# Two graph layers on one core: the first step's attended tiles are projected in groups of two and three

## The chip, the cores and the metric

The kernel runs on one NeuronCore of a Trainium2 chip. The metric is the time of one execution in microseconds (us) of the device; lower is better. A core has TensorE (matmuls and transposes, writing to PSUM), VectorE, ScalarE and GpSimd, and SyncE, which here issues all transfers between HBM and SBUF. Each engine works through its own list of instructions in order; semaphores tie the lists together.

## The reference

N = 1354 nodes with D = 512 features. Only the first step of the first layer matters for the change.

```python
h = relu(layernorm(x))
R = (adj + I) / rowsum(adj + I)
Z, Xf, Xa = 0, h, h
for s in range(2):                       # D_ATTN = 64
    logits = (Xa @ W1) @ W2 @ (Xa @ W3).T
    A = softmax of the largest logits of each row, as many as
        hold 0.9 of the row's probability (sorted, cumulated)
    Xf = R @ Xf
    Xa = A @ Xa
    Z += Xf @ U1[s] + Xa @ U2[s]
x = x + layernorm(h + Z) * gamma + beta
# second layer: 1e-8 * ones @ normalized((adj + adj.T) / 2 + I), times relu(layernorm(x)), added
```

## The kernel before, in words

The nodes are cut in NT = 11 tiles of P = 128 rows; the last has 74. Wherever a product needs more accuracy than one fp32r matmul gives, both operands are kept as a high part and a low part (value minus high part), and three matmuls are accumulated (`PASSES`: high by high, high by low, low by high). ScalarE writes the high part and VectorE the low part, always in this order.

The stage of the change is the loop `for i in range(NT)` on TensorE in which the chosen weights of step one, E, are multiplied with h to give the attended tiles Xa of step two. An iteration i of it does, in this order:

- `panel_of_weights(NT + i + 1)`: 11 transposes of the next tile's weights into a wide PSUM tile (L1544). ScalarE copies it to PAN (L782) and VectorE subtracts (L1062).
- `turn_product(2 * NT + i - 1, i - 1)`: 4 transposes (L1462) of the attended tile i - 1, which ScalarE had read from ACC[0] with its row scale (`product_out`, L796). They go to ACC[1]. ScalarE writes the high part of the turned tile to TR (`t_high_part`, L708), VectorE the low part (`t_low_part`, L1033), and SyncE stores both to xat_d in HBM (L450), since the product with U2 needs them later.
- `graph_product(i, ...)`: 33 matmuls of 512 columns (L1563) into ACC[0].
- `join_flags(i + 3)`: a tiny matmul (L1521) that joins the flags "this row needs more rounds" of tile i + 3 over the partitions. It waits for VectorE's L1062 of this iteration, since it writes in the same PSUM tile.
- `project(i - 1, ...)`: queries and keys of tile i - 1. The moving operand is the turned tile in TR (128 columns), the stationary one the weights in PAN: 3 passes by 4 blocks of 128 features, for queries and for keys, so 24 matmuls of 128 columns (L1475) into ACC[1]. ScalarE copies both to Q and to the keys in XB (`qk_high_part`, L716 and L717), VectorE subtracts (`qk_low_part`, L1040 and L1041).

ACC[1] has one user at a time: the next `turn_product` waits for `qk_low` of the projection before it.

VectorE's order in the same iteration is `weigh(0, i + 2)` (reads the joined flag at L1241, then E minus the values not taken, L1268), `qk_low_part(i - 2)`, `choose(0, i + 3)` (L1224, L1203 to L1211, L1231), `t_low_part`, `panel_low_part(NT + i + 1)`. `choose` and `join_flags` stop when i + 3 reaches NT, so the iterations i = 8 to 10 have little work on VectorE. Iteration 0 turns and projects nothing; iteration 1 turns tile 0 and projects it at its end.

After the loop tile 10 is turned and projected, and the logits of step two start (`logits(1, i)`, L1532), which need all queries and keys. Exponentials, the search for thresholds, the product with U2 and so on stand behind them.

XB holds U1 in its first 8192 columns up to the last `g_tile`, which ends ahead of iteration 0; then these columns are idle until the second half of step two.

In the first pass of the program the queries and keys of h itself are projected in batches of up to four tiles (`project_batch`, L1493; 512, 512 and 330 columns), with copies at L698 and L699 and subtractions at L1004 and L1006.

Of the kernel before, what the change touches and what calls it, by code (L numbers as in the profile page):

```python
# [28 lines left out]
F32 = mybir.dt.float32  # L29
# [4 lines left out]
ALU = mybir.AluOpType  # L34
# [21 lines left out]
def gnn_kernel(nc, x, adj, w1, w2, w3, u1_0, u1_1, u2_0, u2_1, gamma, beta, out):  # L56
# [21 lines left out]
    def rows(i):  # L78
        return P if i < NT - 1 else LAST
# [7 lines left out]
    with ctx:  # L87
# [3 lines left out]
        def sem(name):  # L91
            return ctx.enter_context(nc.semaphore(name))
# [89 lines left out]
        def keys(half, a, b):  # L182
            o = KO + half * N
            return XB[:, o + a:o + b]
# [24 lines left out]
        def tr(slot, half, k=None):  # L209
            o = (2 * slot + half) * D  # L210
            return TR[:, o:o + D] if k is None else TR[:, o + k * P:o + (k + 1) * P]

        def ar(i):
            return AR[0:rows(i), (i % 2) * N:(i % 2 + 1) * N]

# [49 lines left out]
        tr_stored = [sem(f"tr_stored{k}") for k in range(2)]  # L265
# [84 lines left out]
        def total(slot):  # L350
            return (NT - slot + 1) // 2

        def tr_stores(n):

            return sum(1 for m in range(n % 2, n + 1, 2) if m >= 2 * NT)

        def qk_count(i):

            return NB + i + 1

        def bank(n):

            return n % 2 if n < NT else 1

        def tile_used(eng, n):

            if n < 2 * NT:
                eng.wait_ge(g_made, n - NT + 1)
            else:
                eng.wait_ge(qk_made, qk_count(n - 2 * NT))  # L370

        u1_first_tile = (NT * D) // N

# [7 lines left out]
        def _(sp):  # L381
# [64 lines left out]
            for i in range(NT):  # L446
                n = 2 * NT + i
                sp.wait_ge(t_high, n + 1)
                sp.wait_ge(t_low, n + 1)
                sp.dma_start(xat_d[i], TR[:, (n % 2) * 2 * D:(n % 2 + 1) * 2 * D].bitcast(F32)).then_inc(tr_stored[n % 2], 16)  # L450


            def load_xat(i):
                n = 2 * NT + i
# [203 lines left out]
        def _(act):  # L658
# [42 lines left out]
            def t_high_part(n):  # L701

                act.wait_ge(turned, n + 1)
                if n >= NT + 2:
                    tile_used(act, n - 2)
                if n >= NT + 2 and tr_stores(n - 2):
                    act.wait_ge(tr_stored[n % 2], 16 * tr_stores(n - 2))
                nc.scalar.copy(tr(n % 2, 0), ACC[bank(n)][:, :]).then_inc(t_high, 1)  # L708

            def qk_high_part(i):  # L710

                act.wait_ge(qk_made, qk_count(i))
                o = i * P
                c = rows(i)
                a = ACC[1]
                nc.scalar.copy(Q[:, o:o + c], a[:, 0:c])  # L716
                nc.scalar.copy(keys(0, o, o + c), a[:, P:P + c]).then_inc(qk_high, 1)  # L717

            for i in range(NT + 1):
                if i in (0, 3, 7):  # L720
# [95 lines left out]
            for i in range(NT):  # L816
                if i + 1 < NT:
                    panel_high_part(NT + i + 1)
                if i >= 1:
                    t_high_part(2 * NT + i - 1)  # L820
                act.wait_ge(weights_made, i + 1)
                product_out(NT + i, rD)
                if i >= 1:
                    qk_high_part(i - 1)
            t_high_part(3 * NT - 1)
            qk_high_part(NT - 1)
            def u2_high_part(j):
                act.wait_ge(u2_loaded, 16 * (j + 1))
                if j == 0:

                    act.wait_ge(product_made, 2 * NT)
                    act.wait_ge(qk_made, qk_count(NT - 1))
                nc.scalar.copy(u2(j, 0), AR[:, 0:HALF]).then_inc(u2_high, 1)

            u2_high_part(0)
# [110 lines left out]
        def _(dve):  # L946
# [83 lines left out]

            def t_low_part(n):
                dve.wait_ge(t_high, n + 1)
                nc.vector.tensor_tensor(tr(n % 2, 1), ACC[bank(n)][:, :], tr(n % 2, 0).bitcast(F32),  # L1033
                                        ALU.subtract).then_inc(t_low, 1)

            def qk_low_part(i):
                dve.wait_ge(qk_high, qk_count(i))
                o, c = i * P, rows(i)
                a = ACC[1]
                nc.vector.tensor_tensor(Q[DA:P, o:o + c], a[DA:P, 0:c], Q[DA:P, o:o + c].bitcast(F32), ALU.subtract)  # L1040
                nc.vector.tensor_tensor(keys(1, o, o + c), a[:, P:P + c], keys(0, o, o + c).bitcast(F32),  # L1041
                                        ALU.subtract).then_inc(qk_low, 1)

            def row_max(s, i):
# [253 lines left out]
            for i in range(NT):  # L1298
                if i + 2 < NT:
                    weigh(0, i + 2)  # L1300
                if i >= 2:
                    qk_low_part(i - 2)
                if i + 3 < NT:
                    choose(0, i + 3)
                if i >= 1:
                    t_low_part(2 * NT + i - 1)
                if i + 1 < NT:
                    panel_low_part(NT + i + 1)
            qk_low_part(NT - 2)
            t_low_part(3 * NT - 1)  # L1310
            qk_low_part(NT - 1)
            for i in range(NT):
                row_max(1, i)
                if i in (1, 7):
# [127 lines left out]
        def _(pe):  # L1442
# [20 lines left out]
                                               ident[0:R, 0:R])  # L1463
                last.then_inc(turned, 1)

            def project(i, n):

                pe.wait_ge(t_high, n + 1)
                pe.wait_ge(t_low, n + 1)
                c = rows(i)  # L1470
                for which in range(2):
                    m = 0
                    for wh, th in PASSES:
                        for k in range(KB):
                            last = nc.tensor.matmul(ACC[1][:, which * P:which * P + c], wqk(which, wh, k),  # L1475
                                                    tr(n % 2, th, k)[:, 0:c], start=(m == 0),
                                                    stop=(m == 3 * KB - 1))
                            m += 1
                last.then_inc(qk_made, 1)
# [41 lines left out]
                nc.tensor.matmul(flag_sum(m), flag[:, 0:1], flag[:, 0:1], start=True, stop=True).then_inc(flags_joined, 1)  # L1521

            def logits(s, i):
                pe.wait_ge(qk_low, NB + NT * s)
# [115 lines left out]
            for i in range(NT):  # L1640
                if i + 1 < NT:
                    panel_of_weights(NT + i + 1)
                if i >= 1:
                    if i == 1:
                        pe.wait_ge(g_low, NT)
                    else:
# [140 lines left out]
```

## Time and profile before

| what | value |
|---|---|
| time, median of 3 runs | 1059.67 us (1059.35 to 1063.36) |
| the profiled execution's own time | 1058.28 us |
| its span | 1056.5 us |
| TensorE busy | 858.8 us (81%) |
| VectorE busy | 682.9 us (65%) |
| ScalarE busy | 306.8 us (29%) |
| mean granted clock of TensorE | 0.898 |

The page of the profile gives busy time of each engine over the whole span; the chain of waits goes back from the last instruction, at each step to what released it. In the timeline a row is start, duration, engine, line, operation, and in brackets how long the engine stood idle before it and what released it. The granted clock is 1.00 at 2.4 GHz and 0.50 at 1.2 GHz. Ends of matmuls are modelled.

### The profile page before, as it was taken

What the parts mean: (1) busy time and instruction counts of PE and PEld (TensorE: products, weight loads), DVE (VectorE), ACT (ScalarE), POOL (GpSimd) and SP (SyncE); (2) the same over time, 40 slices, a digit from 0 to 9 for tenths busy, and PEclk for the clock granted to TensorE, in tenths of its full rate; (3) what the DMA queues carried; (4) which work ended last, traced back from release to release, by engine and by line L of the source; (5) the groups of instructions that cost most, each with busy time, mean ns of one, the idle gap of its engine ahead of it and who ended that gap; (6) DMA issues with size and microseconds to landing.
All of it is one profiled execution on the core that took longest, in us unless ns stands there. A gap on an engine that the chain in (4) does not pass through costs nothing.

```text
span 1056.5 us, 10689 instructions
## 1 busy us (share of the span) xinstructions
PE 858.8 (81%) x3912; PEld 690.0 (65%) x3912; DVE 682.9 (65%) x1248; ACT 306.8 (29%) x441; POOL 102.8 (10%) x144
## 2 busy tenths in 40 slices
PE   3767999999489999859959887475466958999997
PEld 2646888776378887647738665354455747887885
DVE  6467888988777872365689985889987353442010
ACT  5553322231112221255567800111112323321000
POOL 2300000000000000000000000014344660000000
PEclk9986999999789999679989998688678979999999
DMA  8805544532011111274555452101111516434774
GB/s 289 279 4 202 202 185 179 219 148 93 24 69 41 41 42 60 83 246 138 182 200 204 162 213 96 51 1 50 31 32 60 174 52 196 149 94 142 265 252 153
DMA packets 63786, 140.08 MB, mean 133 GB/s; under 512 B 6496, under 2 KB 31300, under 8 KB 59492
## 3 DMA queue, kind: packets, MB, share of 16 engines
q1 hardware_dynamic: 63716, 139.26, 38.1%
q8 instruction: 31, 0.51, 0.2%
q14 instruction: 39, 0.32, 0.1%
HBM read 92.43 MB, written 46.80 MB: 132 GB/s over the span
## 4 chain that ended last, share of the span: by engine, by line
PE 47%; DVE 33%; ACT 7%; issue 5%; DMA 4%; POOL 2%; SPq 1%; DVEq 1%; ACTq 0%; POOLq 0%
PE ACC L1563 27%; DVE X L1129 5%; PE BIG L1681 5%; DVE cand L1203 4%; DVE X L1211 4%; PE ACC L1475 3%; PE ACC L1581 3%; PE BIG L1532 2%; PE BIG L1544 2%; DVE E L1268 2%; DVE PAN L1062 2%; DVE X L1224 2%; DMA E<-in_adj_dram 2%; DVE state L1047 2%; PE BIG L1493 2%
## 5 line engine op out<-in xcount | busy, mean ns | idle before, releaser
L1563 PE MATMUL ACC<-XA,PAN 128*128 128x512 f32 (+3 forms) x1452 | 353.6, 402 | 0.0
L1563 PEld LDWEIGHTS ACC<-XA,PAN 128*128 128x128 f32 (+3 forms) x1452 | 276.7, 191 | 68.1
L1563 PE MATMUL ACC<-XB,PAN 128*128 128x512 f32 (+3 forms) x726 | 178.3, 407 | 1.7 <-DVE STG L1366 1.7
L1129 DVE SCALAR_TENSOR_TENSOR X<-E,state 128x1354 bf16<-128x1354 f32 (+1 forms) x104 | 163.9, 1624 | 0.2
L1563 PEld LDWEIGHTS ACC<-XB,PAN 128*128 128x128 f32 (+3 forms) x726 | 140.3, 195 | 35.7 <-issue 1.9
L853 ACT ACTIVATE X<-E,state 128x1354 bf16<-128x1354 f32 (+1 forms) x56 | 79.1, 1414 | 14.5 <-DVE state L1183 14.5
L637 POOL TENSOR_TENSOR pairs<-pairs 128x2 f32<-128x2 f32 x12 | 2.3, 194 | 723.9 <-DVE pairs L1390 723.9
L1681 PE MATMUL BIG<-PAN,TR 128*128 128x512 f32 (+1 forms) x264 | 65.1, 409 | 4.1 <-ACT E L743 3.3
L1521 PE MATMUL BIG<-flag 128*1 128x1 f32 x44 | 4.1, 163 | 76.9 <-DVE PAN L1062 67.8
L1544 PE MATMUL BIG<-ident_r,E 128*128 128x128 f32 (+3 forms) x363 | 56.6, 316 | 11.9 <-DVE E L1268 7.9
L1062 DVE TENSOR_TENSOR PAN<-BIG,PAN 128x1408 fp32r<-128x1408 f32 x33 | 53.4, 1620 | 15.1 <-ACT PAN L782 14.7
L1681 PEld LDWEIGHTS BIG<-PAN,TR 128*128 128x128 f32 (+1 forms) x264 | 50.2, 192 | 19.0 <-issue 3.7
L796 ACT ACTIVATE STG<-ACC,state 128x512 f32<-128x512 f32 (+1 forms) x22 | 15.1, 688 | 159.0 <-issue 97.6
L1532 PE MATMUL BIG<-XB,Q 128*128 128x512 f32 (+1 forms) x132 | 42.1, 477 | 21.9 <-ACT E L743 18.8
L1544 PEld LDWEIGHTS BIG<-ident_r,E 128*128 128x128 f32 (+3 forms) x363 | 48.1, 164 | 15.5 <-DVE E L1268 8.1
L1521 PEld LDWEIGHTS BIG<-flag 128*1 128x1 f32 x44 | 2.3, 80 | 85.2 <-issue 80.3
L782 ACT CAST PAN<-BIG 128x1408 fp32r<-128x1408 f32 x33 | 43.8, 1329 | 39.3 <-PE BIG L1544 39.3
L1437 DVE TENSOR_TENSOR STG<-ACC,STG 128x512 f32<-128x512 f32 (+1 forms) x11 | 7.6, 691 | 73.6 <-PE ACC L1563 73.6
L1555 PE MATMUL ACC<-XA,ident_r 128*128 128x512 f32 (+1 forms) x66 | 25.7, 474 | 36.2 <-DMA PAN<-panels_d 12.4
L1203 DVE MAX8 cand<-X 128x8 f32<-128x1354 f32 (+1 forms) x33 | 51.9, 1572 | 1.1
L1532 PEld LDWEIGHTS BIG<-XB,Q 128*128 128x128 f32 (+1 forms) x132 | 30.5, 247 | 33.0 <-issue 24.0
L1211 DVE MATCH_REPLACE8 X<-take,X 128x1362 f32<-128x1362 f32 (+1 forms) x33 | 51.5, 1561 | 0.0
(174 smaller groups left out, 996.3 us busy)
## 6 DMA issues: line engine op xcount, KB each, us to landing
PAN<-panels_d SPq DMA_DIRECT2D x22, 1408.0 KB, 6.2
panels_d<-PAN SPq DMA_DIRECT2D x11, 1408.0 KB, 5.4
AR<-in_adj_dram SPq DMA_DIRECT2D x10, 677.0 KB, 6.2
E<-in_adj_dram SPq DMA_DIRECT2D x10, 677.0 KB
E<-in_adj_dram SPq DMA_DIRECT2D x10, 640.0 KB
ht_d<-XB SPq DMA_DIRECT2D x22, 256.0 KB, 3.6
XB<-ht_d SPq DMA_DIRECT2D x11, 512.0 KB, 4.5
xat_d<-TR SPq DMA_DIRECT2D x11, 512.0 KB, 2.6
```

The lines of the kernel that those rows point to most:

```text
L782: nc.scalar.copy(pan(p % 2, 0), BIG[p % 2][:, 0:NW]).then_inc(panel_high, 1)
L853: last = nc.scalar.activation(X[0:R, N + 8:2 * N + 8].bitcast(BF16)[:, o:o + N], Et(i), f, bias=minus_try[0:R, i:i + 1], accum_out=out_[0: ...
L1062: nc.vector.tensor_tensor(pan(p % 2, 1), BIG[p % 2][:, 0:NW], pan(p % 2, 0).bitcast(F32), ALU.subtract).then_inc(panel_low, 1)
L1129: nc.vector.scalar_tensor_tensor(out=scratch(len(evaluated))[0:R, :], in0=Et(i), scalar=t_try[0:R, i:i + 1], in1=Et(i), op0=ALU.is_gt, op1 ...
L1203: sync(nc.vector.max(cand[0:R, :], xs(i)))
L1211: sync(nc.vector.match_replace(xs(i, pad=True), take[0:R, :], xs(i, pad=True), 0.0))
L1475: last = nc.tensor.matmul(ACC[1][:, which * P:which * P + c], wqk(which, wh, k), tr(n % 2, th, k)[:, 0:c], start=(m == 0), stop=(m == 3 * ...
L1532: last = nc.tensor.matmul(BIG[i % 2][0:R, a:b], Q[:, i * P:i * P + R], keys(half, a, b), start=(half == 0), stop=(half == 1))
L1544: last = nc.tensor.transpose(BIG[p % 2][0:c, k * P:k * P + R], src[:, k * P:k * P + c], ident[0:R, 0:R])
L1563: last = nc.tensor.matmul(acc[0:R, :], pan(slot, ph)[0:c, k * P:k * P + R], nat(rhs, rh, k), start=(m == 0), stop=(m == n - 1))
L1581: last = nc.tensor.matmul(ACC[1][0:R, :], lhs[:, 0:R], u1(j, uh, k), start=(m == 0), stop=(m == 6 * KB - 1))
L1681: last = nc.tensor.matmul(BIG[i % 2][0:R, j * D:(j + 1) * D], tr(i % 2, th, k)[:, 0:R], u2(j, uh, k), start=(m == 0), stop=(m == 3 * KB - 1))
```

## The change

TR's place for the attended tiles of step one is taken by two group buffers in the first 6144 columns of XB (where U1 was). Each holds the high and low parts of up to three turned tiles, so that the tiles of a group lie side by side for every block of 128 features. The groups are (0,1), (2,3), (4,5), (6,7) and (8,9,10). A group is projected at once, 24 matmuls of 256 columns, or of 330 for the last, after the product of iteration 2, 4, 6 and 8 and, for the last group, after the loop. The keys of the last group go to ACC[0], since ACC[1] has not the room. ScalarE and VectorE copy and subtract a group at a time. A transpose inside a group waits only for the subtraction of the tile before it. The stores to xat_d are written from the group buffers. The loads of these tiles later still go to TR.

```diff
+        GROUPS = [(i, i + 1) for i in range(0, NT - 3, 2)] + [(NT - 3, NT - 2, NT - 1)]
+        NG = len(GROUPS)
+        def group(i):
+            return min(i // 2, NG - 1)
+        def group_columns(q):
+            return sum(rows(i) for i in GROUPS[q])
+        def xt(i, half):
+            o = (group(i) % 2) * 24 * P + half * 12 * P
+            t = GROUPS[group(i)].index(i)
+            return XB[:, o:o + 12 * P].rearrange("p (k c) -> p k c", k=KB)[:, :, t * P:(t + 1) * P]
+        def xt_group(q, half, k):
+            o = (q % 2) * 24 * P + half * 12 * P + k * 3 * P
+            return XB[:, o:o + group_columns(q)]
+        def keys_bank(q):
+            c = group_columns(q)
+            return ACC[1][:, 2 * P:2 * P + c] if c <= 2 * P else ACC[0][:, 0:c]
...
# SyncE
-                sp.dma_start(xat_d[i], TR[:, (n % 2) * 2 * D:(n % 2 + 1) * 2 * D].bitcast(F32)).then_inc(tr_stored[n % 2], 16)
+                sp.dma_start(xat_d[i].rearrange("p (k c) -> p k c", c=P),
+                             xt_both(i).bitcast(F32)).then_inc(xt_stored[group(i) % 2], 16)
             def load_xat(i):
                 if i < 2:
-                    tile_used(sp, 3 * NT - 1)
-                    sp.wait_ge(tr_stored[(3 * NT - 2) % 2], 16 * tr_stores(3 * NT - 2))
-                    sp.wait_ge(tr_stored[(3 * NT - 1) % 2], 16 * tr_stores(3 * NT - 1))
+                    sp.wait_ge(g_made, NT)
+                    for q in (NG - 2, NG - 1):
+                        sp.wait_ge(xt_stored[q % 2], 16 * xt_stores(q))
...
# ScalarE
+            def xt_high_part(i):
+                act.wait_ge(turned, 2 * NT + i + 1)
+                q = group(i)
+                if q >= 2:
+                    act.wait_ge(qk_made, qk_count(q - 2))
+                    act.wait_ge(xt_stored[q % 2], 16 * xt_stores(q - 2))
+                else:
+                    act.wait_ge(g_made, NT)
+                nc.scalar.copy(xt(i, 0), ACC[1][:, :].rearrange("p (k c) -> p k c", k=KB)).then_inc(t_high, 1)
+            def qk_high_part(q):
+                act.wait_ge(qk_made, qk_count(q))
+                o = GROUPS[q][0] * P
+                c = group_columns(q)
+                nc.scalar.copy(Q[:, o:o + c], ACC[1][:, 0:c])
+                nc.scalar.copy(keys(0, o, o + c), keys_bank(q)).then_inc(qk_high, 1)
...
-                if i >= 1:
-                    qk_high_part(i - 1)
-            t_high_part(3 * NT - 1)
-            qk_high_part(NT - 1)
+                if i >= 2 and i % 2 == 0 and i // 2 <= NG - 1:
+                    qk_high_part(i // 2 - 1)
+            xt_high_part(NT - 1)
+            qk_high_part(NG - 1)
...
# VectorE
-                if i >= 2:
-                    qk_low_part(i - 2)
+                if i >= 3 and i % 2 == 1 and i // 2 <= NG - 1:
+                    qk_low_part(i // 2 - 1)
...
# TensorE
-            def project(i, n):
-                pe.wait_ge(t_high, n + 1)
-                pe.wait_ge(t_low, n + 1)
-                c = rows(i)
-                for which in range(2):
+            def project(q):
+                pe.wait_ge(t_high, 2 * NT + GROUPS[q][-1] + 1)
+                pe.wait_ge(t_low, 2 * NT + GROUPS[q][-1] + 1)
+                c = group_columns(q)
+                for which, out_ in ((0, ACC[1][:, 0:c]), (1, keys_bank(q))):
...
+            def free_for_turn(i):
+                if i == 0:
+                    pe.wait_ge(g_low, NT)
+                elif i == GROUPS[group(i)][0]:
+                    pe.wait_ge(qk_low, qk_count(group(i) - 1))
+                else:
+                    pe.wait_ge(t_low, 2 * NT + i)
...
                 if i >= 1:
-                    if i == 1:
-                        pe.wait_ge(g_low, NT)
-                    else:
-                        pe.wait_ge(qk_low, qk_count(i - 2))
+                    free_for_turn(i - 1)
                     turn_product(2 * NT + i - 1, i - 1)
...
                 if i + 3 < NT:
                     join_flags(i + 3)
-                if i >= 1:
-                    project(i - 1, 2 * NT + i - 1)
-            pe.wait_ge(qk_low, qk_count(NT - 2))
+                if i >= 2 and i % 2 == 0 and i // 2 <= NG - 1:
+                    project(i // 2 - 1)
+            free_for_turn(NT - 1)
             turn_product(3 * NT - 1, NT - 1)
-            project(NT - 1, 3 * NT - 1)
+            pe.wait_ge(product_read, 2 * NT)
+            project(NG - 1)
```

## Rows read from the trace of the kernel before

**Rows 1.** The page, busy us (share of the span) and instructions.

```profile
PE 858.8 (81%) x3912; PEld 690.0 (65%) x3912; DVE 682.9 (65%) x1248; ACT 306.8 (29%) x441; POOL 102.8 (10%) x144
```

**Rows 2.** Windows: length, busy by engine (instructions), granted clock, DMA share, GB/s.

```profile
299.72:311.28 11.56, 9.52 (x50) 7.83 (x51) 9.77 (x18) 2.51 (x3) 0.00 (x0) 1.00 0.08 32
311.28:328.26 16.98, 16.98 (x74) 15.07 (x74) 10.35 (x20) 2.25 (x4) 0.00 (x0) 0.70 0.11 44
352.97:365.33 12.36, 12.36 (x76) 10.49 (x76) 10.35 (x20) 2.94 (x5) 0.00 (x0) 1.00 0.11 43
390.03:438.52 48.49, 43.30 (x260) 36.77 (x259) 10.52 (x19) 10.21 (x21) 0.00 (x0) 0.92 0.12 48
```

**Rows 3.** The chain of waits in a steady iteration: start us, us, what.

```profile
353.16 2.83 PE ACC L1475 x24
355.98 1.22 PE BIG L1544 x11
357.21 0.59 PE ACC L1462 x4
357.80 7.53 PE ACC L1563 x33
```

**Rows 4.** Timeline of VectorE and ScalarE in the same iteration.

```profile
353.19 0.15 DVE L1241 COPY flag<-BIG 1x1 f32<-1x1 f32 x1 [0.37 <-PE BIG L1521]
...
356.02 0.27 ACT L716 CAST Q<-ACC 128x128 fp32r<-128x128 f32 x1 [2.27 <-PE ACC L1475]
...
356.49 0.29 DVE L1040 TENSOR_TENSOR Q<-ACC,Q 64x128 fp32r<-64x128 f32 x1 [0.20 <-ACT XB L717]
...
357.00 1.62 DVE L1224 SCALAR_TENSOR_TENSOR X<-E,state 128x1354 f32<-128x1354 f32 x1
...
363.57 1.61 DVE L1062 TENSOR_TENSOR PAN<-BIG,PAN 128x1408 fp32r<-128x1408 f32 x1
```

**Rows 5.** Timeline of TensorE at the end of the iteration without a projection.

```profile
311.28 0.19 PE L1521 MATMUL BIG<-flag 128*1 128x1 f32 x2 [2.04 <-DVE PAN L1062]
```

**Rows 6.** The chain of waits in the iteration after it.

```profile
311.47 5.31 PE ACC L1475 x24
316.78 2.37 PE BIG L1544 x11
319.15 0.85 PE ACC L1462 x4
```

**Rows 7.** The chain of waits, last tile (its projection has 74 columns).

```profile
430.29 0.49 PE ACC L1462 x4
...
432.26 5.32 PE ACC L1475 x24
...
438.52 4.90 PE BIG L1532 x12
```

**Rows 8.** The chain of waits, first pass: the batch of 330 columns, its last subtraction.

```profile
47.63 3.95 PE BIG L1493 x24
...
52.92 0.51 DVE XB L1006
```

**Rows 9.** Groups by form, 0 to 55 us: count, busy us, mean ns, idle before.

```profile
L675 ACT CAST PAN<-ACC 128x256 fp32r<-128x256 f32 x2 | 0.6, 370 | 0.0
...
L1017 DVE TENSOR_TENSOR PAN<-ACC,PAN 128x256 fp32r<-128x256 f32 x2 | 0.8, 420 | 1.0 <-ACT PAN L675 1.0
```

**Rows 10.** Timeline of TensorE behind another pause, in the stage before.

```profile
233.49 0.66 PE L1462 MATMUL ACC<-ident_r,STG 128*128 128x128 f32 x4 [2.05 <-DVE XB L1084]
```

**Rows 11.** Timeline, ScalarE's read of the last product.

```profile
426.58 0.68 ACT L796 ACTIVATE STG<-ACC,state 74x512 f32<-74x512 f32 x1 [7.16 <-PE ACC L1563]
```

**Rows 12.** DMA issues: engine, count, KB each, median us from issue to landing.

```profile
ht_d<-XB SPq DMA_DIRECT2D x22, 256.0 KB, 3.6
...
xat_d<-TR SPq DMA_DIRECT2D x11, 512.0 KB, 2.6
```

**Rows 13.** Window over the end of the stage, columns as in rows 2.

```profile
430.00:450.00 20.00, 14.93 (x52) 12.54 (x52) 9.50 (x9) 6.96 (x9) 0.00 (x0) 0.57 0.36 121
```

More of the change, by code:

```diff
@@ L211, in tr, with xt_both @@
             return TR[:, o:o + D] if k is None else TR[:, o + k * P:o + (k + 1) * P]
+        GROUPS = [(i, i + 1) for i in range(0, NT - 3, 2)] + [(NT - 3, NT - 2, NT - 1)]
[8 more added lines that the diff above has]
+            return XB[:, o:o + 12 * P].rearrange("p (k c) -> p k c", k=KB)[:, :, t * P:(t + 1) * P]
+        def xt_both(i):
+            o = (group(i) % 2) * 24 * P
+            t = GROUPS[group(i)].index(i)
+            return XB[:, o:o + 24 * P].rearrange("p (k c) -> p k c", c=3 * P)[:, :, t * P:(t + 1) * P]
+        def xt_group(q, half, k):
[4 more added lines that the diff above has]
+            return ACC[1][:, 2 * P:2 * P + c] if c <= 2 * P else ACC[0][:, 0:c]
         def ar(i):
@@ L264, in gnn_kernel @@
         ht_stored = [sem(f"ht_stored{k}") for k in range(2)]
-        tr_stored = [sem(f"tr_stored{k}") for k in range(2)]
+        xt_stored = [sem(f"xt_stored{k}") for k in range(2)]
         h_stored = sem("h_stored")
@@ L351, in total, with xt_stores, qk_count @@
             return (NT - slot + 1) // 2
[L353 to L359, printed above, removed]
+        def xt_stores(q):
+            return sum(len(GROUPS[k]) for k in range(q % 2, q + 1, 2))
+        def qk_count(q):
+            return NB + q + 1
         def bank(n):
             return n % 2 if n < NT else 1
-        def tile_used(eng, n):
-            if n < 2 * NT:
-                eng.wait_ge(g_made, n - NT + 1)
-            else:
-                eng.wait_ge(qk_made, qk_count(n - 2 * NT))
         u1_first_tile = (NT * D) // N
@@ L704, in t_high_part @@
                 if n >= NT + 2:
[L705 to L713, printed above, removed]
-                c = rows(i)
-                a = ACC[1]
-                nc.scalar.copy(Q[:, o:o + c], a[:, 0:c])
-                nc.scalar.copy(keys(0, o, o + c), a[:, P:P + c]).then_inc(qk_high, 1)
+                    act.wait_ge(g_made, n - NT - 1)
+                nc.scalar.copy(tr(n % 2, 0), ACC[1][:, :]).then_inc(t_high, 1)
+            def xt_high_part(i):
[13 more added lines that the diff above has]
+                nc.scalar.copy(keys(0, o, o + c), keys_bank(q)).then_inc(qk_high, 1)
             for i in range(NT + 1):
@@ L819, in _ @@
                 if i >= 1:
-                    t_high_part(2 * NT + i - 1)
+                    xt_high_part(i - 1)
                 act.wait_ge(weights_made, i + 1)
                 product_out(NT + i, rD)
-                if i >= 1:
-                    qk_high_part(i - 1)
-            t_high_part(3 * NT - 1)
-            qk_high_part(NT - 1)
+                if i >= 2 and i % 2 == 0 and i // 2 <= NG - 1:
+                    qk_high_part(i // 2 - 1)
+            xt_high_part(NT - 1)
+            qk_high_part(NG - 1)
             def u2_high_part(j):
@@ L831, in u2_high_part @@
                     act.wait_ge(product_made, 2 * NT)
-                    act.wait_ge(qk_made, qk_count(NT - 1))
+                    act.wait_ge(qk_made, qk_count(NG - 1))
                 nc.scalar.copy(u2(j, 0), AR[:, 0:HALF]).then_inc(u2_high, 1)
@@ L1032, in t_low_part, with xt_low_part, qk_low_part @@
                 dve.wait_ge(t_high, n + 1)
-                nc.vector.tensor_tensor(tr(n % 2, 1), ACC[bank(n)][:, :], tr(n % 2, 0).bitcast(F32),
+                nc.vector.tensor_tensor(tr(n % 2, 1), ACC[1][:, :], tr(n % 2, 0).bitcast(F32),
                                         ALU.subtract).then_inc(t_low, 1)
[L1036 to L1041, printed above, removed]
+            def xt_low_part(i):
+                dve.wait_ge(t_high, 2 * NT + i + 1)
+                nc.vector.tensor_tensor(xt(i, 1), ACC[1][:, :].rearrange("p (k c) -> p k c", k=KB),
+                                        xt(i, 0).bitcast(F32), ALU.subtract).then_inc(t_low, 1)
+            def qk_low_part(q):
+                dve.wait_ge(qk_high, qk_count(q))
+                o, c = GROUPS[q][0] * P, group_columns(q)
+                nc.vector.tensor_tensor(Q[DA:P, o:o + c], ACC[1][DA:P, 0:c], Q[DA:P, o:o + c].bitcast(F32), ALU.subtract)
+                nc.vector.tensor_tensor(keys(1, o, o + c), keys_bank(q), keys(0, o, o + c).bitcast(F32),
                                         ALU.subtract).then_inc(qk_low, 1)
@@ L1305, in _ @@
                 if i >= 1:
-                    t_low_part(2 * NT + i - 1)
+                    xt_low_part(i - 1)
                 if i + 1 < NT:
                     panel_low_part(NT + i + 1)
-            qk_low_part(NT - 2)
-            t_low_part(3 * NT - 1)
-            qk_low_part(NT - 1)
+            xt_low_part(NT - 1)
+            qk_low_part(NG - 1)
             for i in range(NT):
@@ L1464, in turn_tile @@
                 last.then_inc(turned, 1)
-            def project(i, n):
-                pe.wait_ge(t_high, n + 1)
-                pe.wait_ge(t_low, n + 1)
-                c = rows(i)
-                for which in range(2):
+            def project(q):
[3 more added lines that the diff above has]
+                for which, out_ in ((0, ACC[1][:, 0:c]), (1, keys_bank(q))):
                     m = 0
@@ L1474, in project @@
                         for k in range(KB):
-                            last = nc.tensor.matmul(ACC[1][:, which * P:which * P + c], wqk(which, wh, k),
-                                                    tr(n % 2, th, k)[:, 0:c], start=(m == 0),
+                            last = nc.tensor.matmul(out_, wqk(which, wh, k), xt_group(q, th, k), start=(m == 0),
                                                     stop=(m == 3 * KB - 1))
@@ L1523, in logits @@
             def logits(s, i):
-                pe.wait_ge(qk_low, NB + NT * s)
+                pe.wait_ge(qk_low, NB + NG * s)
                 if i >= 2:
```

2 lines of the change are left out of this document (removed).

## The prediction

> **What bounds the kernel now.** I began with the page: TensorE is busy for 81% of the span [rows 1], more than any other engine, but that is a mean over stages. The change lives in one stage, the first step's attended product (11 iterations, 299.7 to 438.5 us), so I cut that stretch at the flag matmuls of L1521, which close one iteration's product and open the next [rows 2]. The steady iteration takes 12.36 us with TensorE busy for all of it. The chain of waits through it is TensorE alone [rows 3]: projection 2.83, panel transposes 1.22, tile transposes 0.59, product 7.53, flags 0.18.
>
> Read alone, that says that projection time is worth its full length. The timeline of VectorE in the same iteration says otherwise [rows 4]. It takes the joined flag at 353.19, weighs, waits 0.20 us for ScalarE's copies of the projection, splits queries and keys, chooses from 357.00 (nothing but its own order holds it then) and ends the panel at 365.18. The next flag matmul starts at 365.33, and it waits for that panel as well as for the product. So two chains close at the same moment. The test is the one iteration that has no projection [rows 2, 5]: flag to flag it took 11.56 us, and there TensorE was busy for 9.52 and idle for 2.04, released by VectorE's L1062. VectorE's own pace is thus 11.56 us (8.33 from the start of choosing to the flag, 357.00 to 365.33 above, and 3.23 before it). This is the floor of every iteration in which tiles are still chosen.
>
> The iteration after that pause is the dear one: 16.98 us [rows 2]. The granted clock averages 0.70 over it, which is 10.2 us at the lower level, 1.2 GHz, and its projection costs 5.31 us in place of 2.83 [rows 6].
>
> **What the change does to the projections.** Eleven projections of 24 matmuls become four of 256 columns and one of 330. A 128-column matmul takes 0.118 us (2.83/24) at 2.4 GHz and 0.221 (5.31/24) at 1.2 GHz, and at 1.2 GHz one of 74 columns takes just as long, 0.222 [rows 7]. So the columns don't set this price, the weights do. Half of a 512-column matmul (7.53/33 = 0.228) is 0.114, under the 0.118. But 330 columns took 0.165 [rows 8], and a line from 128 to 330 gives 0.148 at 256. Bounds: 2.83 to 3.55 us for a group of two; I take 2.95, near the lower end, for the reason just given.
>
> The rows show 2.83 us for 24 matmuls of 128 columns. The Trainium skill ("TensorE: Matmul & The Clock Gate", section "Back-to-back issue gap") gives 134 cycles for 128 columns and 262 for 256. By that rule grouping two tiles would save nothing, 24 x 2 x 134 against 24 x 262 cycles. The measured 0.118 us is about twice that rule's 56 ns, and the measurement decides.
>
> **An iteration with a group's projection.** The split of queries and keys gets wider, and TensorE's next transposes (first of a new group, same bank) and VectorE's choosing both stand behind it. ScalarE's copies at 256 columns cost 0.370 each [rows 9] against 0.27 at 128; two of them delay VectorE's start from 0.51 to 0.72 us after the projection. VectorE's two subtractions grow from 0.29 to 0.42 each [rows 4, 9]. Choosing then starts about 1.50 us after the projection's end in place of 1.02. Iteration: 3.01 + 0.12 (the wider matmuls) + 1.50 + 8.33 = 12.96 us. On TensorE: 3.13 + 1.69 (transposes of the panel hidden in it) + 0.59 + 7.53 = 12.94, the same.
>
> **An iteration without one** costs 11.56 us [rows 2], with TensorE idle for 2.04 of it. From the flag at 328.26 to that at 390.03 five iterations take 61.77 us now; they become 3 x 12.96 + 2 x 11.56 = 62.0. So there, where most of the projections lie, I expect **+0.2 us, no gain**: what TensorE is spared turns into waiting for VectorE. Bounds: -0.1 to +2.
>
> **The slow iteration** (311.28 to 328.26). The projection goes from it, and VectorE's wait for it too. TensorE: transposes 2.37 + 0.85 [rows 6], product from 314.7. If the clock stays down until 321.5 as now, 6.85 us of the product run at half rate (3.4 us worth of work) and the other 4.1 follow: end at 325.7, **2.6 us** saved. If it rises sooner, more; the floor is 11.56, which would save 5.4. I take 3.0.
>
> **The clock in the new pauses.** Two iterations that were seamless now end in a 2.04 us pause. After the same pause at 309.2 the clock fell. After one of 2.05 us in the stage before it did not: four transposes took 0.66 us right behind it, the fast level's time [rows 10]. So a fall is about an even bet each time. A fall costs from 0 to 4.6 us (16.98 - 12.36); the columns are denser now (256 for each weight load), so I expect shorter stretches, and take 2.0 us lost over both. Bounds 0 to 9.2.
>
> The row shows a fall from 2.4 to 1.2 GHz behind a 2.04 us pause. The Trainium skill ("TensorE: Matmul & The Clock Gate", section "Loop structure matters more than you think") says that matmuls kept back to back stay fast and waits between them do not, a rule that speaks against this change. With every new pause followed by a fall as dear as the measured one the time is rival B's.
>
> **From flag 390.03 to the logits at 438.52**, 48.49 us [rows 2]. Now nothing is chosen any more and TensorE sets the pace. After: flags and transposes 0.18 + 1.22 + 0.59, product 7.53 (9.5); projection of tiles 6 and 7, 2.95 (12.5); then 1.70 until the next transposes, since copy and split stand in front; 0.66 + 7.52 (22.3). The next transposes have no projection ahead of them and must wait for ScalarE's read of the product, 0.68 us [rows 11] and two hops, 0.85 in all; 0.62 + 7.69 (31.5); again 0.85; then 1.97, as now from the last transposes to the last projection [rows 7] (34.3). The projection of 330 columns takes 3.95 [rows 8] at the fast level or about 7.2 at the slow one. It stands behind 2.8 us in which only 0.5 are transposes, so I take 5.5 (39.8). From its end to the first logits 1.85, as in the first pass [rows 8] (51.58 to 53.43), against 0.95 now: 41.7. **Saved 6.8 us** (5.1 to 8.4). The first logits, 4.90 us at the slow level [rows 7], may gain up to 1.2; I count none.
>
> **What costs nothing.** ScalarE's and VectorE's conversions of the tiles write with a stride; their length stays 0.59 and 0.69, and both lie under the product. The stores to xat_d come out of four separate 128-column pieces. Now they land in 2.6 us; the like-shaped ht_d stores took 3.6 each for half the bytes [rows 12], so at most 7.2. A slot is written again two groups later, over 20 us. The last store is issued as the last projection starts; SyncE's loads queue behind it, and the first to matter, the second U2 and g, are issued at 447 us, behind VectorE's split of U2. If that cover were gone it would cost the difference, 3 us.
>
> **Sum:** -3.0 + 0.2 + 2.0 - 6.8 = -7.6 us. Durations are from the profiled execution, 1058.28 us (span 1056.5), giving 1050.7; it lies 1.4 under the median, 1059.67, from which the sum is **1052.0 us**. Everything behind the logits waits on them through the exponentials, so the gain carries to the end. With all bounds together: 1044 to 1064.
>
> **Rivals.**
> A, TensorE bounds throughout: the eleven projections, 35.6 us, shrink to 4 x 2.95 + 5.5, some 18 us gone, 1041 us. For it: the chain of waits. Against: the 11.56 us iteration.
> B, both new pauses drop the clock as the first did, 4.6 us each, and the last projection is slow: -3.0 + 0.2 + 9.2 - 5.1 = +1.3, 1061 us. For it: the one exact precedent [rows 2]. Against: the pause of 2.05 us that did no harm.
> C, the clock stays down longer. From 430.8 on it is down for 17.2 us (2 x 0.43 x 20) [rows 13], in a stretch with pauses. Two such stretches cost 8.6 us each: -3.0 + 0.2 + 17.2 - 5.1 = +9.3, **1069 us, slower**. It decides once the two new pauses bring over 26 us at the lower level. Against: in the middle of the stage no other pauses keep it down.
> D, the gain is made but a transfer of the next stage (g, the panels) then ends last: 1057 to 1060. Against: those transfers are issued relative to the logits.
>
> **Chances.** The forecast with its own range, 1046 to 1057: 0.68, of which 0.60 is faster by over 0.5% (about what a measurement of this kernel can tell from no change). A 0.05, B 0.17 (0.14 of it within 0.5%), C 0.05, D 0.05. Faster 0.60 + 0.05 = 0.65; within 0.5% 0.08 + 0.14 + 0.05 = 0.27; slower 0.03 + 0.05 = 0.08. The range 1046 to 1060 leaves out A, C and most of B.
>
> **What the profile after would show.** Flag to flag, the iterations alternate 11.6 and 12.9 us; TensorE idles 2 us before every second L1521, released by L1062; a 256-column projection takes 2.83 to 3.0 us; the granted clock dips after one or both pauses; logits of step two start near 431 us. I am wrong if the iterations without a projection are shorter than 11.5 (then A), or if the stretch 328 to 390 grows by over 4 us (then B or C).

## The result and the profile after

The changed kernel takes 1052.03 us (median of 10 runs, 1049.62 to 1055.37) against 1059.51 us before (10 runs, 1055.80 to 1064.76). The ratio is 0.993, with a 95% interval of 0.9912 to 0.9947: 7.5 us less. The prediction said 1052.0. That the number fits so well is luck in part: two of its terms are off by about 2 us each, in opposite directions. The profiled execution took 1051.12 us, its span is 1049.3.

First the windows of the changed kernel, cut at its flag matmuls (L1552) as [rows 2] are. Columns: length, busy us of PE, PEld, DVE, ACT, POOL (with instructions), granted clock, DMA share, GB/s.

```profile
299.10:310.65 11.55, 9.50 (x50) 7.82 (x51) 9.76 (x18) 2.53 (x4) 0.00 (x0) 1.00 0.04 13
310.65:322.71 12.06, 11.13 (x50) 9.42 (x51) 9.76 (x18) 2.51 (x3) 0.00 (x0) 0.86 0.15 46
322.71:335.78 13.07, 12.63 (x75) 10.70 (x76) 10.61 (x20) 2.47 (x4) 0.00 (x0) 1.00 0.13 42
335.78:347.78 12.00, 9.50 (x51) 7.82 (x51) 9.77 (x18) 3.20 (x4) 0.00 (x0) 1.00 0.14 44
347.78:362.34 14.56, 14.12 (x74) 12.18 (x75) 10.62 (x20) 2.47 (x4) 0.00 (x0) 0.88 0.12 38
362.34:374.35 12.01, 9.52 (x51) 7.83 (x51) 9.76 (x18) 3.19 (x4) 0.00 (x0) 1.00 0.14 45
374.35:388.87 14.52, 14.11 (x74) 12.18 (x75) 10.60 (x21) 2.47 (x4) 0.00 (x0) 0.88 0.13 38
388.87:430.52 41.65, 35.48 (x189) 28.64 (x188) 9.47 (x13) 10.19 (x15) 0.00 (x0) 0.96 0.26 82
```

| stretch | before | after | difference |
|---|---|---|---|
| up to the flag of iteration 1 | 311.28 | 310.65 | -0.6 |
| iteration 2 | 16.98 | 12.06 | -4.9 |
| iterations 3 to 7 | 61.77 | 66.16 | +4.4 |
| from there to the logits | 48.49 | 41.65 | -6.8 |
| logits to the end | 618.0 | 618.8 | +0.8 |
| span | 1056.5 | 1049.3 | -7.2 |

The five iterations in the middle, in which most tiles are projected, got slower by 4.4 us. TensorE's own work shrank there; its timeline shows where the time went.

```profile
347.78 0.19 PE L1552 MATMUL BIG<-flag 128*1 128x1 f32 x2 [2.50 <-DVE PAN L1095]
347.91 4.62 PE L1507 MATMUL ACC<-XB,PAN 128*128 128x256 f32 x24
...
354.16 0.66 PE L1494 MATMUL ACC<-ident_r,STG 128*128 128x128 f32 x4 [0.44 <-DVE XB L1074]
...
398.22 3.02 PE L1507 MATMUL ACC<-XB,PAN 128*128 128x256 f32 x24
...
412.01 0.63 PE L1494 MATMUL ACC<-ident_r,STG 128*128 128x128 f32 x4 [0.92 <-ACT STG L825]
...
423.18 5.42 PE L1507 MATMUL ACC<-XB,PAN 128*128 128x330 f32 x24 [1.49 <-DVE XB L1067]
430.52 2.73 PE L1563 MATMUL BIG<-XB,Q 128*128 128x512 f32 x12 [1.92 <-DVE XB L1074]
```

The iteration without a projection ends in a wait for VectorE's panel (2.50 us), and the projection behind it runs at the lower clock, 4.62 us. The same 24 matmuls at full clock take 3.02 in this view and 2.88 in the chain of waits, 0.120 us each. The waits for the split (0.44), for ScalarE's read (0.92) and ahead of the last projection (1.49) are those that were added up in the prediction.

The second thing is on VectorE. After the flag's copy (L1274) its sequencer loads the value (L1275) and branches. Chain of waits of the changed kernel, iteration 4:

```profile
336.00 0.16 DVE flag L1274
336.19 0.75 DVEq L1275
336.97 0.18 DVEq L1275
...
337.77 0.18 DVE state L1296
```

In the kernel before, the same load in iteration 1 (line 1242):

```profile
299.95 0.16 DVE flag L1241
300.13 0.30 DVEq L1242
300.47 0.18 DVEq L1242
...
301.27 0.17 DVE state L1263
```

The load takes 0.75 us in place of 0.30. The same delay stands in every iteration from the second on: the gap from the end of the copy to the reciprocal is 1.60 to 1.68 us, against 1.17 to 1.19 before. It coincides with the store of the turned tile to xat_d. Its issues after the change (before: [rows 12]):

```profile
xat_d<-XB SPq DMA_DIRECT2D x11, 512.0 KB, 3.5
```

Two half microseconds of a store in the kernel before, the second with the value load at 311.69 in it (the last figure is GB/s):

```profile
310.50:311.00 0.50, 0.00 (x0) 0.00 (x0) 0.50 (x1) 0.00 (x0) 0.00 (x0) 1.00 1.07 434
...
311.50:312.00 0.50, 0.50 (x3) 0.50 (x4) 0.15 (x1) 0.00 (x0) 0.00 (x0) 0.50 0.51 205
```

One of the changed kernel, in its value load (311.06 to 311.87):

```profile
311.00:311.50 0.50, 0.50 (x4) 0.50 (x4) 0.03 (x1) 0.00 (x0) 0.00 (x0) 0.50 0.98 295
```

In pieces of 512 bytes in place of 4096 the store takes 3.5 us, not 2.6, and moves 295 GB/s, not 434. (The page counts 9856 packets more than before, as 11 stores of 1024 packets in place of 128 give.) So the flag's value load falls into it; before, the store was ending when the load began. The Trainium skill ("DMA: Bandwidth & Descriptors", section "Specifications") gives 512 bytes as the least transfer for line rate. The trace does not agree with that here: at 512 bytes about a third of the rate was lost.

### The profile page after: what moved, and what is told of

Read it like the earlier page. It is cut to its first block, busy times and chain, and to the rows that moved or that the text cites. A ratio compares the mean times of both kernels' runs of the same rounds, so it can differ in the third digit from the quotient of the medians.

```text
span 1049.3 us, 10371 instructions
## 1 busy us (share of the span) xinstructions
PE 841.1 (80%) x3768; PEld 671.7 (64%) x3768; DVE 681.2 (65%) x1236; ACT 305.7 (29%) x429; POOL 102.9 (10%) x144
## 4 chain that ended last, share of the span: by engine, by line
DVE 38%; PE 37%; ACT 8%; DMA 7%; issue 5%; POOL 2%; SPq 1%; DVEq 1%; ACTq 0%; POOLq 0%
PE ACC L1594 20%; DVE X L1162 5%; PE BIG L1719 5%; DVE cand L1236 4%; DVE X L1244 4%; PE ACC L1612 3%; DMA out_dram<-STG 3%; DVE X L1257 3%; DVE E L1301 2%; DVE PAN L1095 2%; ACT X L882 2%; DVE state L1080 2%; PE ACC L1507 2%; DMA E<-in_adj_dram 2%; PE BIG L1524 2%
## 5 line engine op out<-in xcount | busy, mean ns | idle before, releaser
L1552 PE MATMUL BIG<-flag 128*1 128x1 f32 x44 | 4.1, 163 | 81.2 <-DVE PAN L1095 71.5
L1575 PE MATMUL BIG<-ident_r,E 128*128 128x128 f32 (+3 forms) x363 | 57.5, 320 | 11.7 <-DVE E L1301 7.9
L1552 PEld LDWEIGHTS BIG<-flag 128*1 128x1 f32 x44 | 2.4, 80 | 89.6 <-issue 83.6
L1563 PE MATMUL BIG<-XB,Q 128*128 128x512 f32 (+1 forms) x132 | 39.2, 449 | 23.9 <-ACT E L772 19.9
L1563 PEld LDWEIGHTS BIG<-XB,Q 128*128 128x128 f32 (+1 forms) x132 | 28.1, 228 | 34.7 <-issue 25.2
```

Source lines behind the costliest of these rows:

```text
L1575: last = nc.tensor.transpose(BIG[p % 2][0:c, k * P:k * P + R], src[:, k * P:k * P + c], ident[0:R, 0:R])
```

## The experiments

The runs of one kernel spread widely (e9: 1044.57 to 1055.78 us), and several kernels have only 5 or 6. So I read each experiment first in its stretch from the flag of iteration 1 to the logits of step two: 127.24 us before, 119.87 after. That is one profiled execution for each kernel, and one fall of the clock more or less moves it by about 1.5 us. Each ratio is to runs of the kernel before that were made beside it (medians 1059.29 to 1059.95 us).

| kernel | median us | ratio to before, 95% interval | flag of iteration 1 to logits, us |
|---|---|---|---|
| changed kernel | 1052.03 | 0.993 (0.9912 to 0.9947) | 119.87 |
| e1_tile_major | 1049.41 | 0.9898 (0.9876 to 0.992) | 117.29 |
| e2_last_only | 1055.51 | 0.995 (0.9933 to 0.9966) | 123.42 |
| e3_mixed | 1049.52 | 0.9899 (0.9883 to 0.9914) | 116.21 |
| e4_fill | 1058.29 | 0.9986 (0.9969 to 1.0003) | 125.70 |
| e5_fill_pauses | 1049.87 | 0.991 (0.9882 to 0.9939) | 119.70 |
| e6_one_pass | 1060.54 | 0.9997 (0.9979 to 1.0014) | 127.91 |
| e7_mixed_spare | 1044.26 | 0.9851 (0.9826 to 0.9877) | 114.64 |
| e8_before_fill | 1057.28 | 0.9969 (0.9955 to 0.9983) | 124.34 |
| e9_dense_fill | 1049.63 | 0.9899 (0.987 to 0.9928) | 116.75 |
| e10_late_store | 1050.45 | 0.9904 (0.9886 to 0.9921) | 116.74 |

### Does VectorE hold the middle of the stage? (e6)

```diff
-                    for wh, th in PASSES:
+                    for wh, th in (PASSES[:1] if 1 <= i <= 6 else PASSES):
...
-                                                    stop=(m == 3 * KB - 1))
+                                                    stop=(m == (KB if 1 <= i <= 6 else 3 * KB) - 1))
```

> The kernel before, with only the first of the three passes (8 of 24 matmuls) in the projections of tiles 1 to 6: the low-order parts of their queries and keys are left out. TensorE has 1.9 us less to do in each of six iterations. Theory 1 (VectorE has a floor right under TensorE's 12.36 us): VectorE needs 11.56 plus 0.6 for the split of queries and keys, so the iterations take 12.15 us and TensorE waits 1.7 in each: 1.2 us less in all if the clock stays up, 1058.4 us, or slower if it falls. Rival A (TensorE sets the pace): 10.5 us per iteration, 11.3 us less, 1048.3 us.

Nothing of 11.3 us. Iterations 3 to 7 take 12.17 to 12.20 us each, and TensorE waits 1.54 to 1.57 in each for VectorE's split of queries and keys. A window of this kernel:

```profile
338.85:351.02 12.17, 10.62 (x58) 8.69 (x59) 10.34 (x20) 3.04 (x5) 0.00 (x0) 1.00 0.11 44
```

And the wait in it, from the timeline of TensorE:

```profile
342.85 0.66 PE L1462 MATMUL ACC<-ident_r,STG 128*128 128x128 f32 x4 [1.55 <-DVE XB L1041]
```

TensorE does 1.7 us less than in the steady iteration of [rows 2] (12.36 busy there, 10.62 here), and the iteration is shorter by 0.19. The clock did not fall in these pauses. Rival A is out: a microsecond taken from TensorE here brought 0.1. The stretch as a whole is 0.7 us longer than before, since the clock fell behind the middle: the product of iteration 10 took 9.12 us in place of 7.94.

Two chains close together here too. One runs over both engines: flag, VectorE's weighing and split, TensorE's transposes and product (342.85 - 338.85 + 8.17 = 12.17). The other is VectorE's own, whose panel ends 0.14 us before the next flag matmul:

```profile
349.27 1.61 DVE L1062 TENSOR_TENSOR PAN<-BIG,PAN 128x1408 fp32r<-128x1408 f32 x1
```

```profile
351.02 0.19 PE L1521 MATMUL BIG<-flag 128*1 128x1 f32 x2
```

So e6 shows that TensorE's own work is not the limit; the floor of VectorE by itself is what the iterations without a projection show.

### Where the gain comes from (e2, e8)

e2 groups only the last three tiles (the loop conditions follow the groups):

```diff
-        GROUPS = [(i, i + 1) for i in range(0, NT - 3, 2)] + [(NT - 3, NT - 2, NT - 1)]
+        GROUPS = [(i,) for i in range(NT - 3)] + [(NT - 3, NT - 2, NT - 1)]
```

> Only the last three tiles are projected together; tiles 0 to 7 are projected alone, at the ends of iterations 1 to 8, as before. Theory 1 (the iterations in which tiles are chosen give nothing; the gain comes from the slow iteration and from those behind the choosing): the slow iteration of 17 us and the steady ones of 12.4 (up to 12.6 if the value load is later) come back, only the end is shorter, by 4.8 us: 1054.7 us, up to 1056.5 with the later value load. Rival (the gain is that of TensorE's projection time, the same for each tile that is grouped): 3 of 11 tiles grouped give about a third of the 7.5 us, 1057 us.

The slow iteration is back (312.37 to 329.20, 16.83 us). The steady ones from iteration 4 on take 12.60 to 12.63, with the gap at 1.60 to 1.63: VectorE had 0.2 us to spare there and needs 0.45 more. From the flag of iteration 7 to the logits, 43.76 us: 4.7 less than the 48.49 before, for three tiles. The median, 1055.5, lies between the two figures given for theory 1.

e8 is the kernel before with one pause filled:

```diff
                 graph_product(i, (NT + i) % 2, XA, ACC[0]).then_inc(product_made, 1)
+                if i == 1:
+                    pe.wait_ge(weights_made, i + 3)
+                    for _ in range(17):
+                        nc.tensor.matmul(BIG[(NT + i) % 2][:, NW + 16:3 * 512], wqk(0, 0, 0), wqk(0, 0, 0)[:, 0:3 * 512 - NW - 16],
+                                         start=True, stop=True)
```

> The kernel before, with 17 extra matmuls of 112 columns in the one pause of 2.04 us at the end of iteration 1, nothing grouped. Theory 1 (the 4.9 us that the change saved in the next iteration are mostly the price of the clock's fall, which needs no grouping to be saved): that iteration takes 12.4 instead of 17.0 us, 4.6 us less in all, 1055 us. Rival (the iteration is long for another reason, such as the projection of tile 0 itself): it stays near 17 us, 1059.7 us.

The clock stays up and the iteration takes what every steady one does, 4.6 us less than in [rows 2]:

```profile
312.89:325.24 12.35, 12.35 (x74) 10.48 (x75) 10.34 (x20) 2.25 (x4) 0.00 (x0) 1.00 0.11 44
```

The median is lower by 2.6 us; in the profiled execution the clock fell at 415.3, where it had stayed up before, and gave some back (the product of iteration 10 took 9.27 us in place of 7.94). So most of what the change wins in iteration 2 is the price of one pause, and 17 idle matmuls buy it too. The changed kernel does not avoid the fall: the clock averages 0.86 over its iteration 2, 3.4 us at the lower level (2 x 0.14 x 12.06) where it was 10.2. With no projection there the work fits under VectorE's 12.06 all the same. In iteration 2 the low stretch was long only where 128-column matmuls stood right behind the pause: the clock averages 0.70 over iteration 2 before, in e2 and in e6 (about 10 us at the lower level each), and 0.85 or 0.86 in the changed kernel, e1, e3, e7 and e10 (3.2 to 3.5 us). Why the clock came back sooner is not shown.

### The clock behind the new pauses (e4, e5, e9)

e4 and e5 put matmuls as in e8 into the changed kernel: e4 18 of them at i in (1, 3, 5, 7), e5 17 at i in (1, 2, 4, 6).

> The changed kernel, with 18 extra matmuls of 112 columns into unused columns behind the product of iterations 1, 3, 5 and 7, the ones that end without a projection, so that TensorE is busy in the pause. Theory 1 (the two new pauses drop the granted clock, and the projections behind them take 4.6 instead of 2.9 us): no fall at either, projections at 2.9, iterations with one 13.0 instead of 14.5: 3.2 us less, 1048.8 us; the first slow stretch may go as well, without effect on the time, as VectorE holds that iteration. Rival (the 14.5 us come from the waits and not from the clock): no change or the extra work on top, 1052 us or more.

e4 missed its aim. The pauses end iterations 2, 4 and 6, so three of its four fillings stood in iterations with no pause to fill. They cost 1.8 to 1.9 us each (iterations 5 and 7 took 16.37 and 16.43 us for 14.56 and 14.52), and iteration 3 too was caught by a fall (16.07 for 13.07). The one that was placed right kept the clock up through iteration 1's pause and gained nothing, as said: iteration 2 took 12.05.

> The changed kernel, with 17 extra matmuls of 112 columns at the end of iterations 1, 2, 4 and 6, which are the ones whose flag matmul waits about 2 to 2.5 us for VectorE (the run with the extra matmuls in iterations 1, 3, 5 and 7 put three of its four fillings where there was no pause). Theory 1 (the clock falls in the pauses, and that is what makes every second iteration 14.5 instead of 13.0 us): no low stretch between 310 and 390 us, projections of 256 columns at 2.9 us, 3.0 us less than the changed kernel, 1049 us. Rival (the low clock is no cause): 14.5 us stays, 1052 us or more.

Neither theory. The clock now stayed up in iteration 2, but it still fell at 347.6 and 374.9, and those two iterations still took 14.52 and 14.55. The stretch is that of the changed kernel within 0.2 us, so the lower median does not come from the stage, and its interval overlaps that of the changed kernel. A filling of narrow matmuls was not enough there, which left the question open; e9 fills more densely.

```diff
+                if i in (1, 2, 4, 6):
...
+                    for _ in range(7):
+                        nc.tensor.matmul(BIG[(NT + i) % 2][:, NW + 16:3 * 512], wqk(0, 0, 0), wqk(0, 0, 0)[:, 0:3 * 512 - NW - 16],
+                                         start=True, stop=True)
+                    pe.wait_ge(product_read, NT + i + 1)
+                    for _ in range(5):
+                        nc.tensor.matmul(ACC[0][:, :], wqk(0, 0, 0), wqk(0, 0), start=True, stop=True)
```

> The changed kernel with the pauses at the end of iterations 1, 2, 4 and 6 filled by 7 matmuls of 112 columns and, once ScalarE has read the product, 5 of 512 columns. The 17 matmuls of 112 columns had not kept the clock up before the second and third projection. Theory 1 (the clock's fall is what makes these iterations 14.5 us): no low stretch between 310 and 390 us, iterations with a projection 13.0 to 13.1 us, flag of iteration 1 to the logits 117 in place of 119.9 us. Rival (the fall is no cause): still 14.5 us. As single medians scatter by 1 to 2 us, the stretch is the better measure than the time.

No fall from 310 to 390 us, and the iteration that took 14.56 us takes 13.07:

```profile
338.22:350.21 11.99, 11.64 (x64) 9.62 (x63) 9.76 (x18) 3.20 (x4) 0.00 (x0) 1.00 0.14 44
350.21:363.28 13.07, 12.63 (x75) 10.70 (x76) 10.61 (x20) 2.47 (x4) 0.00 (x0) 1.00 0.13 42
```

The stretch is 116.75 us, 3.1 less than in the changed kernel (117 expected). A fall costs 1.5 us here.

### The late value load (e1, e10)

e1 stores each tile in one piece: `xt(i, half)` is `XB[:, o:o + 4 * P]` with `o` counted tile by tile, the store takes `XB[:, o:o + 8 * P]`, and the projection reads

```diff
-            o = (q % 2) * 24 * P + half * 12 * P + k * 3 * P
-            return XB[:, o:o + group_columns(q)]
+            o = (q % 2) * 24 * P
+            b = XB[:, o:o + 24 * P].rearrange("p (t m c) -> p m t c", t=3, c=P)
+            return b[:, half * KB + k, 0:len(GROUPS[q]), :]
```

> The changed kernel, but each turned tile lies in one piece in the group buffer (4096 bytes per partition, as in TR), so its store is made of large pieces again; the projection reads two or three pieces of 128 columns (the last one 384 columns, of which 330 are used). Theory 1 (VectorE's value load behind each flag takes 0.45 us longer because it falls into a store of 512-byte pieces): the gap from the flag copy to the reciprocal goes back from 1.62 to 1.18 us, iterations without a projection from 12.0 to 11.56 us, stores land in 2.6 us; about 1.4 us less there, up to 0.5 more for the last projection, so 1051 us. Rival (the gap grew because VectorE's code lies elsewhere): gap and iterations stay as in the changed kernel, 1052 to 1053 us.

The store lands in 2.6 us, the gap is back at 1.17 to 1.19 and the iterations without a projection at 11.55 to 11.57. Moreover one of the two new pauses (2.06 and 2.08 us long now) dropped the clock and the other did not, within one execution. The two iterations behind them:

```profile
348.70:363.11 14.41, 14.14 (x74) 12.20 (x75) 10.61 (x20) 2.47 (x4) 0.00 (x0) 0.88 0.10 38
374.68:387.74 13.06, 12.62 (x75) 10.70 (x76) 10.60 (x21) 2.47 (x4) 0.00 (x0) 1.00 0.11 42
```

e10 leaves the layout and only holds the store back on SyncE:

```diff
                 sp.wait_ge(t_low, n + 1)
+                sp.wait_ge(weights_made, min(i + 5, NT))
                 sp.dma_start(xat_d[i].rearrange("p (k c) -> p k c", c=P),
```

> The changed kernel, with each store of a turned tile held back on SyncE until VectorE has weighed the next tile, so that the 512-byte pieces move after the value load and not during it. Theory 1 (the overlap delays the value load): gap from flag copy to reciprocal 1.18 us in every iteration, iterations without a projection 11.56 us, stores still 3.5 us. Rival (layout or code of the changed kernel is the cause, or the large pieces of the other layout were): the gap stays 1.62 us and the iterations 12.0.

Stores still 3.5 us, gap 1.17 to 1.19 in every iteration, iterations without a projection 11.55 to 11.57. Flag copy and reciprocal of iteration 2:

```profile
312.71 0.15 DVE L1275 COPY flag<-BIG 1x1 f32<-1x1 f32 x1 [0.37 <-PE BIG L1553]
314.04 0.16 DVE L1297 RECIPROCAL state<-state 128x1 f32<-128x1 f32 x1 [1.18 <-issue]
```

So it is the overlap in time, and not the layout by itself or the place of the code. e2 and e4 have the counterexamples within themselves. In e2 the flag that ends its slow iteration came at 329.2, when the store issued at 325.6 was through, and the gap behind it was 1.17; all others from iteration 2 on were 1.60 or more. In e4 the gap was 1.17 to 1.19 behind the three iterations that the misplaced fillings had made longer. Whether a store in pieces of 4096 bytes would delay the load as much is not shown, since in the kernel before and in e1 it was ending when the load began. Nor is this store the only thing that can lengthen a load: one of 0.56 us stands at 266.79 in the kernel before.

e10 takes 3.1 us off the stretch of the changed kernel: 0.5 in iteration 2, 0.9 in the two iterations without a projection, and 1.5 because only one of its two pauses (2.03 and 2.07 us long, not 2.50 and 2.49) dropped the clock. That the shorter pause spared the fall is not shown; in e4 pauses of 2.04 and 2.06 us both dropped it.

### Groups at the two ends only (e3, e7)

e3 uses groups (0,1), 2, 3, 4, 5, (6,7), (8,9,10) in e1's layout:

```diff
+        GROUPS = [(0, 1)] + [(i,) for i in range(2, NT - 5)] + [(NT - 5, NT - 4), (NT - 3, NT - 2, NT - 1)]
```

> Groups (0,1), 2, 3, 4, 5, (6,7), (8,9,10), with tiles in one piece each. No iteration in the middle is without a projection, so none has the pause. Theory 1: iteration after the first pause 11.6 to 12.1 us, then one of 13.0 and four of 12.4, no fall of the clock in them; from the flag of tile 10 to the logits as in the changed kernel: 11 us less than before, 1048.4 us. Rival (fewer projections are always better, pauses cost nothing): slower than the changed kernel, 1054 us or more.

Iteration 2 takes 11.55 us, iteration 3 13.07, the four behind it 49.40 together with TensorE busy throughout and the clock at 1.00:

```profile
337.19:386.59 49.40, 49.40 (x297) 41.93 (x297) 41.38 (x81) 11.77 (x20) 0.00 (x0) 1.00 0.11 44
```

The stretch, 116.21 us, is 1.1 less than e1's 117.29, but e1 had one fall of the clock in it (14.41 for 13.06), and the medians are equal (1049.52 and 1049.41). So this order avoids the falls and is not shown to be faster.

e7 adds spare matmuls of 112 columns ahead of the last projection:

```diff
+            pe.wait_ge(weights_made, NT)
+            spare(7)
             free_for_turn(NT - 1)
             turn_product(3 * NT - 1, NT - 1)
+            spare(11)
```

> The kernel with groups (0,1), 2, 3, 4, 5, (6,7), (8,9,10), and spare matmuls of 112 columns behind the last product (7) and behind the last tile's transposes (11), where TensorE waits for ScalarE and VectorE. Theory 1 (the last projection took 5.4 to 6.0 us because the clock fell ahead of it): no fall at 422 us, last projection of 384 columns about 4.5 instead of 6.0 us, 1048 us. Rival: last projection as before and the spare matmuls in its way, 1050 us.

The last projection, 384 columns, takes 4.40 us in place of 5.97 in e3:

```profile
417.80 1.42 PE L1699 MATMUL BIG<-PAN 128*128 128x112 f32 x11
419.49 4.40 PE L1508 MATMUL ACC<-XB,PAN 128*128 128x384 f32 x24 [0.28 <-DVE XB L1068]
```

With 1044.26 us it is the fastest of all, 1.5% under the kernel before (interval 1.2% to 1.7%). Of the 5.3 us between its median and e3's the stretch accounts for 1.6, and the two profiled executions differ by 2.0 in all (spans 1045.5 and 1047.5); what the rest is, in the clock of later stages or scatter, I did not settle.

## Why the prediction was right, and where it was not

**What bounds the stage** held. The prediction read a floor of 11.56 us from the one iteration without a projection [rows 2, 5], though the chain of waits named only TensorE. In e6 the iteration stayed at 12.17 with 1.7 us less for TensorE to do (the prediction's figures give 12.15), and e1 and e10 show the floor at 11.55 to 11.57.

**The 256-column matmul**: 0.120 us, 2.88 for a projection (2.95 taken, 2.83 to 3.55 as bounds). An iteration with one: 13.07 (12.96).

**"What costs nothing"** is the step that failed. The store's longer transfer was looked at only for who waits for its data. It delays VectorE's value load by 0.45 us in each iteration, and where VectorE is the floor this is on the path: 12.0 for 11.56, 0.9 us over the two iterations that the prediction priced at 11.56, and 12.06 for 11.55 in iteration 2.

**The clock in the new pauses**, 2.0 us taken, was 2.9: both pauses dropped it in the profiled execution, at 1.5 us each (14.56 and 14.52 against 13.07). So the condition of rival B, a fall in both pauses, held, and one of the prediction's own signs of being wrong was met: the stretch from 328 to 390 us grew by 4.4 us, and it had named over 4. Only the price was not B's. Each fall was shorter than the one that had been priced. The clock averages 0.88 over 14.56 us, about 3.5 us at the lower level, against 10.2 in [rows 2]. That is why rivals B and C, which took 4.6 and 8.6 us for each, did not come. Over the middle the sum is 0.23 + 0.89 (value load) + 2.94 (clock) + 0.33 (13.07 for 12.96, three times) = 4.39, as measured; the prediction had 2.2.

**The slow iteration** gave 4.9, not 3.0. The term was taken near the case that the clock stays down as long as before; it came back after 3.4 us, not 10.2, and VectorE's 12.06 was what remained.

**The end** gave 6.84 (6.8 taken). The one 330-column projection took 5.43, between its levels, as taken.

So -4.9 + 4.4 - 6.8 = -7.3 stands against -3.0 + 2.2 - 6.8 = -7.6: two errors cancelled, and that part of the fit is luck. What the deal amounts to is now known: 11.7 us are won, in iteration 2 and where nothing is chosen any more, and 4.4 of them go back in the middle. **Rival D** did not come either: from the logits to the end the time grew by 0.8 us. The part ahead of the change, which the change leaves alone, differs by 0.6 between the same two executions, so the 0.8 is no sign of such a transfer.

## What to carry to other kernels

When the chain of waits names one engine in a loop, look for an iteration in which that engine has less to do, as iteration 1 here: how long it takes is the floor that the second engine sets, and only the difference can be won. Shorten the busiest engine where it really ends last, and keep it without pauses elsewhere; here groups at the two ends with single tiles in the middle did as well as groups everywhere in the same layout (medians 1049.52 and 1049.41 us), with no pause in the middle that could drop the clock. And a transfer off the path can still be on it through what it slows while it runs.

## What the runs showed of the hardware

- A value load on VectorE's sequencer took 0.68 to 0.81 us in place of 0.30 while a store in pieces of 512 bytes was running; shifting the store in time brought the short load back.
- 512 KB from SBUF to HBM, issue to landing: 3.5 us in pieces of 512 bytes, 2.6 in pieces of 4096.
- fp32r matmuls at 2.4 GHz: 0.118 us for 128 columns, 0.120 for 256, 0.165 for 330, 0.228 for 512. A second tile of 128 columns is all but free.
- Two pauses of 2.06 and 2.08 us in one execution (e1): TensorE's clock fell to 1.2 GHz behind the first and stayed at 2.4 behind the second. e10 has the same with 2.03 and 2.07 us. Matmuls of 112 columns in a pause did not always keep it up; ending the filling with five of 512 columns did in all four pauses of e9.
